# The edge tensor product with 248 product columns in two chunks of 128, a ring of three product buffers and a later scatter

**Trace summary.** One profiled execution on the slowest core, in us unless ns is written; L12 is line 12 of the kernel. 1 busy time (PEld: TensorE's weight loads), 2 busy tenths in 40 slices (PEclk: granted clock), 3 DMA queues, 4 the chain that ended last, 5 costly groups with the idle time before them and its releaser, 6 DMA issues.

```text
span 13523.5 us, 219508 instructions
## 1 busy us (share of the span) xinstructions
PE 7706.8 (57%) x36858; PEld 5690.1 (42%) x36858; DVE 5139.7 (38%) x13938; ACT 5429.8 (40%) x19055; POOL 9188.7 (68%) x9404
## 2 busy tenths in 40 slices
PE   4666666666666666668999998344444442222225
PEld 2333334333334333337888887333333341111114
DVE  2111111111111111113333333555555558888885
ACT  3333333333333333332333332455555534444442
POOL 6777776777776777775777773666666637777663
PEclk9999999999999999999999999999999985555555
DMA  2222222333332222221111111333333324444442
GB/s 58 53 53 53 53 52 48 54 54 53 53 53 48 53 53 53 53 52 18 16 16 16 16 16 27 93 88 87 87 88 88 87 53 109 106 107 107 105 107 58
DMA packets 1580345, 825.74 MB, mean 61 GB/s; under 512 B 1037408, under 2 KB 1483974, under 8 KB 1579269
## 3 DMA queue, kind: packets, MB, share of 16 engines
q1 hardware_dynamic: 1279621, 593.61, 17.6%
q0 software_dynamic: 300672, 231.52, 10.2%
HBM read 598.58 MB, written 225.35 MB: 61 GB/s over the span
## 4 chain that ended last, share of the span: by engine, by line
POOL 28%; issue 24%; DVE 17%; PE 13%; DMA 7%; DVEq 5%; ACT 3%; POOLq 1%; ACTq 0%; SPq 0%
POOL rows L1027 28%; DVE msg L809 4%; DVE arena L801 4%; PE psum L1258 4%; DMA rows<-tab,idx 3%; DVEq L432 3%; DMA rows<-tab_tp,idx 2%; PE psum L1279 2%; PE psum L1249 2%; PE psum L1233 2%; ACT dist L1064 1%; PE psum L1371 1%; DMA idx<-in_src 1%; DVE arena L632 1%; DVE arena L647 1%
## 5 line engine op out<-in xcount | busy, mean ns | idle before, releaser
L1027 POOL DMA_INDIRECT rows<-tab,idx x4698 | 4438.3, 945 | 1608.7 <-issue 1545.0
L1064 ACT ACTIVATE dist<-iota,rel 128x64 f32<-128x64 f32 (+1 forms) x9396 | 2644.6, 344 | 404.8 <-DVE off L414 236.0
L1279 PE MATMUL psum<-onehot,rows 128*33 128x64 f32 x9396 | 1325.0, 312 | 2301.5 <-DMA rows<-tab,idx 1326.9
L1027 POOL DMA_INDIRECT arena<-tab_kv,idx x1566 | 1555.0, 993 | 1154.5 <-issue 395.3
L1279 PEld LDWEIGHTS psum<-onehot,rows 128*33 128x33 f32 x9396 | 959.5, 167 | 3172.6 <-issue 3106.4
L1027 POOL DMA_INDIRECT rows<-tab_cv,idx x1566 | 1548.0, 989 | 811.9 <-issue 375.1
L1027 POOL DMA_INDIRECT rows<-tab_tp,idx x1566 | 1643.2, 1049 | 575.8 <-issue 431.2
L441 DVE TENSOR_TENSOR acc<-acc,psum 33x64 f32 (+2 forms) x2610 | 557.0, 213 | 3705.6 <-PE psum L1279 3685.8
L1069 ACT ACTIVATE onehot<-dist,one 128x192 f32<-128x192 f32 (+1 forms) x3132 | 1507.2, 481 | 747.7 <-PE psum L1427 437.6
L1321 PE MATMUL psum<-onehot,arena 128*96 128x64 f32 x9396 | 1640.6, 371 | 148.0 <-DVE arena L532 146.3
L1321 PEld LDWEIGHTS psum<-onehot,arena 128*96 128x96 f32 x9396 | 1542.9, 278 | 249.5 <-issue 136.0
(11 more groups left out here) (193 smaller groups left out, 7382.8 us busy)
## 6 DMA issues: line engine op xcount, KB each, us to landing
tab_w<-arena SPq DMA_DIRECT2D x522, 384.0 KB
arena<-tab_w SPq DMA_DIRECT2D x522, 384.0 KB, 3.2
arena<-tab_dst SPq DMA_DIRECT2D x522, 192.0 KB
rows<-tab,idx POOLq DMA_INDIRECT x4698
arena<-in_feat SPq DMA_DIRECT2D x522, 48.0 KB
rows<-tab_tp,idx POOLq DMA_INDIRECT x1566, 2.4
arena<-tab_kv,idx POOLq DMA_INDIRECT x1566, 2.9
rows<-tab_cv,idx POOLq DMA_INDIRECT x1566
```

The lines of the kernel that those rows point to most:

```text
L1027: pool.indirect_dma_start(into[:, u, j, 0:width], None, source[:, :], bass.IndirectOffsetOnAxis(ap=idx[:, u, j:j + 1], axis=0)).then_inc(p ...
L1064: ins = A.activation(dist[:, j * width:(j + 1) * width], iota[:, 0:width], ACT.Square, bias=rel[:, bass.ds(it * ring + u, 1), j])
L1279: ins = M.matmul(psum[0:D + 1, u % 2, 0:W], rows[:, u, j, 0:D + 1], onehot[:, u, j, :], start=(j == 0), stop=(j == T - 1))
```

**Timings so far.**

| | before |
|---|---|
| time, median of 3 runs | 13454.6 us (13435.03 to 13466.95) |
| the profiled execution's own time | 13525.3 us |
| its span in the profile | 13523.5 us |
| busy over the span | PE 57%, PEld 42%, DVE 38%, ACT 40%, POOL 68% |
| 6500 to 8000 us: PE busy | 472.78 + 475.93 + 476.39 us |
| 6500 to 8000 us: POOL busy | 388.16 + 388.15 + 387.55 us |
| 6500 to 8000 us: granted TensorE clock | 1.00 |

**Task.**

```python
src = node_irreps[edge_index[0]]
feats = {0: src[:, :M][:, :, None], 1: src[:, M:].reshape(E, M, 3)}   # M = 8
sh = {0: sh0, 1: sh1, 2: sh2}
COMBOS = [(0, 0, 0), (0, 1, 1), (1, 0, 1), (1, 1, 0), (1, 1, 1), (2, 1, 1)]
for idx, (le, ln, lo) in enumerate(COMBOS):
    base = jnp.einsum('ijk,ei,emj->emk', CG[le, ln, lo], sh[le], feats[ln])
    msg[lo] = msg[lo] + jnp.einsum('io,eik->eok', W[idx], base)
agg0 = jax.ops.segment_sum(msg[0].reshape(E, M), tgt, num_segments=N)
agg1 = jax.ops.segment_sum(msg[1].reshape(E, 3 * M), tgt, num_segments=N)
```

**Patch.** The 5 coefficients of `sh2` are multiplied only with the 24 features that they meet: 4 x 32 + 5 x 24 = 248 columns in place of 288, in two multiplies. The columns lie in two chunks of 128, the last 8 of the second held at zero. There are three product buffers, the scatter of a supertile is one turn slot behind its multiply, the copy two, the fold three and the add to the accumulator four. The window columns for the adds are read into registers at the start of each loop turn, and the tables of coefficients are laid out to match.

```diff
-        prod = part(LN, 2 * T * SHK * D).rearrange("p (a t k) -> p a t k", a=2, t=T)
-        fold_in = part(LN + 1728, 2 * T * W, 96).rearrange("p (a n) -> p a n", a=2)
+        prod = part(LN + 4638, C * T * 2 * P).rearrange("p (a t k) -> p a t k", a=C, t=T)
+        fold_in = part(LN + 6942, 4 * W).rearrange("p (a n) -> p a n", a=2)
...
             marks["tp"] = node.n
+            dve.wait_ge(dst_stored, 32)
+            step(V.memset(prod[:, :, :, 248:256], 0.0))
             before_pass(D)
...
-                dve.wait_ge(tp["scattered"], g - 1 + U)
-                V.tensor_tensor(prod[:, u % 2, :, :].rearrange("p t (j f) -> p t j f", j=SHK),
-                                rows[:, u, :, 0:D].unsqueeze(2).to_broadcast([P, T, SHK, D]),
-                                sh[:, u, :, :].unsqueeze(3).to_broadcast([P, T, SHK, D]),
+                dve.wait_ge(tp["scattered"], g - 2 + U)
+                V.tensor_tensor(prod[:, u % C, :, 0:P].rearrange("p t (j f) -> p t j f", j=4),
+                                rows[:, u, :, 0:D].unsqueeze(2).to_broadcast([P, T, 4, D]),
+                                sh[:, u, :, 0:4].unsqueeze(3).to_broadcast([P, T, 4, D]), ALU.mult)
+                V.tensor_tensor(prod[:, u % C, :, P:248].rearrange("p t (j f) -> p t j f", j=5),
+                                rows[:, u, :, DH:D].unsqueeze(2).to_broadcast([P, T, 5, D - DH]),
+                                sh[:, u, :, 4:SHK].unsqueeze(3).to_broadcast([P, T, 5, D - DH]),
                                 ALU.mult).then_inc(tp["prod_ready"], 1)
 
             def tp_turn(here, before):
+                columns = lagging_columns(here, before, off, 4, U, NP)
                 for u in range(U):
                     if a := back(here, before, u, 0):
                         multiply(*a)
-                    if a := back(here, before, u, 3):
-                        add_window(tp, D, "folded", 2, 2, *a)
+                    if a := back(here, before, u, 4):
+                        add_window(tp, D, "folded", 2, 2, *a, columns[u])
...
             def tp_turn(here, before):
                 for u in range(U):
-                    if a := back(here, before, u, 0):
-                        make_onehot(tp, *a, U, 0, W, onehot[:, u, :, :])
-                    if a := back(here, before, u, 1):
+                    if a := back(here, before, u, 2):
                         g, slot = number(a[0], a[2]), a[2]
                         act.wait_ge(tp["scattered"], g + 1 + U)
                         act.wait_ge(tp["folded"], g + 1)
-                        A.activation(fold_in[:, slot % 2, :], psum[0:96, slot % 2, 0:3 * W],
+                        A.activation(fold_in[:, slot % 2, :], psum[:, slot % 2, 0:2 * W],
                                      ACT.Copy).then_inc(tp["fold_copied"], 1)
+                    if a := back(here, before, u, 0):
+                        make_onehot(tp, *a, U, 0, W, onehot[:, u, :, :])
...
-                    if a := back(here, before, u, 2):
+                    if a := back(here, before, u, 3):
...
-                        for c in range(3):
+                        for c in range(2):
                             ins = M.matmul(psum[0:D, 2 + s % 2, 0:W], w_fold[:, c, :],
-                                           fold_in[:, s % 2, c * W:(c + 1) * W], start=(c == 0), stop=(c == 2))
+                                           fold_in[:, s % 2, c * W:(c + 1) * W], start=(c == 0), stop=(c == 1))
                         ins.then_inc(tp["folded"], 1)
-                    if a := back(here, before, u, 0):
+                    if a := back(here, before, u, 1):
...
-                        for c in range(3):
+                        for c in range(2):
                             for j in range(T):
-                                ins = M.matmul(psum[0:96, s % 2, c * W:(c + 1) * W],
-                                               prod[:, s % 2, j, c * 96:(c + 1) * 96],
+                                ins = M.matmul(psum[:, s % 2, c * W:(c + 1) * W], prod[:, s % C, j, c * P:(c + 1) * P],
                                                onehot[:, s, j, :], start=(j == 0), stop=(j == T - 1))
                         ins.then_inc(tp["scattered"], 1)
```

More of the change, by code:

```diff
@@ L160, in build @@
         merge = sb("merge", [P, 2, ATS])
-        w_fold = sb("w_fold", [96, 3, D])
+        w_fold = sb("w_fold", [P, 2, D])
         w_qkv = sb("w_qkv", [D, 3, D])
@@ L190, in build @@
         prev = part(LN + 6824, S)
[L191 to L199, removed]
-        prod = part(LN, 2 * T * SHK * D).rearrange("p (a t k) -> p a t k", a=2, t=T)
-        fold_in = part(LN + 1728, 2 * T * W, 96).rearrange("p (a n) -> p a n", a=2)
+        lent = part(LN + 7346, 1200)
+        cg = lent[:, 0:384].rearrange("r (c i o) -> r c i o", c=2, i=6)
+        w_exp = lent[:, 384:768].rearrange("r (c i o) -> r c i o", c=2, i=6)
+        sel8 = lent[0:8, 768:1024].rearrange("r (c e) -> r c e", c=2)
+        w_l1 = lent[0:8, 1024:1072].rearrange("r (k o) -> r k o", k=6)
+        si_mask = lent[0:D, 1072:1136].rearrange("r (i o) -> r i o", i=2)
+        si_exp = lent[0:D, 1136:1200].rearrange("r (i o) -> r i o", i=2)
+        masked = part(LN + 8560, P)
+        prod = part(LN + 4638, C * T * 2 * P).rearrange("p (a t k) -> p a t k", a=C, t=T)
+        fold_in = part(LN + 6942, 4 * W).rearrange("p (a n) -> p a n", a=2)
         line = part(0, ST, HB)
@@ L292, in build @@
             (flat(X), dram_nodes(t["x"])),
-            (ident[:, :], t["c_ident"]), (cg[:, :, :, :], t["c_cg"]), (sel8[:, :], t["c_sel"]),
+            (ident[:, :], t["c_ident"]), (cg[:, :, :, :], t["c_cg"]), (sel8[:, :, :], t["c_sel"]),
             (si_mask[:, :, :], t["c_si"][0:D, 0:2, :]), (cv_fold[:, :], t["c_si"][:, 2, :]),
@@ L361, in _ @@
             dve.wait_ge(spread_w, 1)
-            for w_rows, r, k, bank in ((w_exp, 96, 6, 0), (si_exp, D, 2, 1)):
-                got = psum[0:r, bank, 0:8 * k].rearrange("r (k o) -> r k o", k=k)
+            for w_rows, r, k, bank, at_col in ((w_exp[:, 0, :, :], P, 6, 0, 0), (w_exp[:, 1, :, :], P, 6, 0, 64),
+                                               (si_exp, D, 2, 1, 0)):
+                got = psum[0:r, bank, at_col:at_col + 8 * k].rearrange("r (k o) -> r k o", k=k)
                 step(V.tensor_copy(w_rows[:, :, 0:8], got))
@@ L371, in _ @@
             settle()
-            for c in range(3):
-                step(V.tensor_tensor(cg[:, c, :, :], cg[:, c, :, :], w_exp[:, :, :], ALU.mult))
+            for c in range(2):
+                step(V.tensor_tensor(cg[:, c, :, :], cg[:, c, :, :], w_exp[:, c, :, :], ALU.mult))
             step(V.tensor_tensor(si_mask[:, :, :], si_mask[:, :, :], si_exp[:, :, :], ALU.mult))
             settle()
-            for c in range(3):
+            for c in range(2):
                 step(V.tensor_reduce(w_fold[:, c, :], cg[:, c, :, :].rearrange("r i o -> r o i"), AX, ALU.add))
@@ L432, in lagging_columns @@
                 _, found = nc.values_load_multi_w_load_instructions(
-                    column[0:1, bass.ds(at_first, n)], engines=[mybir.EngineType.DVE], min_val=0, max_val=largest)
+                    column[0:1, bass.ds(at_first, n)], engines=[mybir.EngineType.DVE], min_val=0, max_val=largest,
+                    skip_runtime_bounds_check_because="the columns are clamped to the accumulator where they are written")
                 return [None] * skip + list(found)
@@ L1222, in _ @@
             pe.wait_ge(loaded, 16 * len(loads))
-            M.matmul(psum[0:96, 0, 0:48], sel8[:, :], w_l1[:, :, :].rearrange("i k o -> i (k o)"),
-                     start=True, stop=True)
-            M.matmul(psum[0:D, 1, 0:16], sel8[:, 0:D], si[:, :, :].rearrange("i k o -> i (k o)"),
+            for c in range(2):
+                M.matmul(psum[:, 0, 64 * c:64 * c + 48], sel8[:, c, :], w_l1[:, :, :].rearrange("i k o -> i (k o)"),
+                         start=True, stop=True)
+            M.matmul(psum[0:D, 1, 0:16], sel8[:, 0, 0:D], si[:, :, :].rearrange("i k o -> i (k o)"),
                      start=True, stop=True).then_inc(spread_w, 1)
@@ L1489, in qmat @@
         return (-1j) ** n * q
-    cg = np.zeros((96, 3, 6, D), np.float32)
+    cg = np.zeros((P, 2, 6, D), np.float32)
     first = (0, 1, 4)
@@ L1502, in _coupling @@
                         outs = slice(0, 8) if lo == 0 else slice(8 + k, D, 3)
-                        cg[32 * (j % 3) + f, j // 3, mix, outs] = c[a, b, k]
+                        row = 32 * j + f if j < 4 else 24 * (j - 4) + f - 8
+                        cg[row, int(j >= 4), mix, outs] = c[a, b, k]
     si = np.zeros((CVM, 3, D), np.float32)
@@ L1512, in _coupling @@
         si[8 + m:D:3, 1, 8 + m::3] = 8 ** -0.5
-    sel = np.zeros((8, 96), np.float32)
-    for r in range(96):
+    sel = np.zeros((8, 2, P), np.float32)
+    for r in range(P):
         f = r % D
-        sel[f if f < 8 else (f - 8) // 3, r] = 1.0
+        sel[f if f < 8 else (f - 8) // 3, 0, r] = 1.0
```

(2 more changed lines are left out.)

**After the run.** The kernel now needs 2.5% less time.

| | before | changed |
|---|---|---|
| time, median | 13455.24 us (4 runs, 13435.03 to 13466.95) | 13122.46 us (4 runs, 13119.35 to 13123.13) |
| ratio, 95% interval | | 0.9754 (0.9737 to 0.9771) |
| span of the profiled execution | 13523.5 us | 13121.3 us |
| tensor-product stage, first to last gather | 2119.3 us | 1993.0 us |
| attention stage, first to last gather | 2526.2 us | 2387.7 us |

The change is faster by 2.5%. The stage that it is about gives 126 us of the 402 us by which the two profiled spans differ; the attention stage gives 138 and the last stage 133, although the diff above leaves their work as it was. The three propagation passes and the gaps between stages agree within 3 us each. The profiled execution of the kernel before took 70 us more than its median (13525.3 against 13455.24), so the stages' differences add up to more than the 333 us between the medians.

What follows compares the result with a forecast made beforehand. The prediction took GpSimd's gathers to bound the tensor-product stage. About half of their 180 us excess would go, 80 to 90 us, against a few microseconds added by the deeper pipeline: 13375 us, between 13290 and 13470.

Steps and rivals of the forecast that it cites:

- Where the change acts: The tensor-product stage, the only place where the prediction looked for an effect; likeliest total 13375 us.
- What bounds the tensor-product stage: Tensor-product stage: GpSimd's gathers fill the time alone, 4.08 us a supertile; TensorE's smaller work by itself worth almost nothing.
- TensorE's new time: Tensor-product stage: scatter and fold instructions together 2.3 + 0.6 = 2.9 us a supertile, from 0.19 us an instruction at 128 columns.
- the deeper pipeline's end: End of the tensor-product stage: the deeper pipeline adds a few microseconds.
- The collision of gather and multiply: Tensor-product stage: a gather beginning just after a multiply waits for its end; with two multiplies some 0.4 us, not 0.8.
- half of 180 us: Tensor-product stage: gathers' excess over 0.94 us each, about 180 us over 522 supertiles; about half goes, 80 to 90 us.
- The timed size of that part: Whole kernel: 80 to 90 us less from shorter gather collisions in the tensor-product stage, likeliest time 13375 us.

**Why the prediction was wrong.**

The change took 333 us off (13455 to 13122, ratio 0.9754); forecast were 80 us, and the range ended at 13290.

- **Where the change acts: missed, and the main cause of the outcome.** The prediction took the tensor-product stage for the only place. But the change also adds the argument `skip_runtime_bounds_check_because` in `lagging_columns`, the function with which VectorE reads the window columns into registers and which the attention stage and the last stage call as well. It drops a range check, a register operation of 183 ns and an assertion of 23 ns, for each of the 1048 columns that these two stages read. The checks came 0.28 us apart on VectorE's sequencer at the start of a loop turn, and in the turn read from the trace VectorE was idle meanwhile. They stood on the path: 524 x 0.28 = 147 us in each stage, by the spacing. The page of the kernel before had the line that reads the columns at 3% of the chain that ended last. With this one line alone added to the kernel before, the time fell by 256 us (ratio 0.9808, 0.9791 to 0.9824), attention from 2526 to 2389 us and the last stage from 2202 to 2078. With the line taken out of the changed kernel, both went back (2528 and 2210 us) and 84 us of gain were left (ratio 0.9938). Both runs were made on a chip on which the kernel before took 13497 us.
- **What bounds the tensor-product stage: held.** It was said that GpSimd's gathers set the pace and that TensorE's smaller work is worth almost nothing. With all of TensorE's saving kept and the two multiplies made one again (a kernel that leaves 32 of its 288 columns out of the sums), the stage took 2089 us, against 1993 with two and 2105 to 2119 with the code of before. In the traces of these kernels the stage's length less the gathers' busy time is 476 us each time, so TensorE's saving gave the gathers no time.
- **TensorE's new time: mis-sized, without effect.** Estimated were 2.9 us a supertile. It was 3.4: the scatter instruction at 128 columns took 1110.7 / 4720 = 0.235 us of busy time, not 0.19. The few microseconds allowed for the deeper pipeline's end did not show either: from the stage's last gather to the next stage's first it was 183.3 us before and 183.7 after.
- **The collision of gather and multiply: mechanism held, number of collisions missed.** It was said that a gather caught behind a multiply waits for its end, that it can get in between two, that a collision would cost 0.4 us in place of 0.8, and that half of 180 us would go. In the stretch from 6500 to 8000 us a long gather went from 1.79 to 1.30 us, so from 0.85 to 0.36 us over the 0.94 us of a free one, as forecast. But there were also fewer: over the whole stage 107 of 1566 gathers took more than 1.0 us, in place of 195, and the gathers' busy time fell by 126 us (1643.2 to 1517.0), not by 80 to 90. With the multiply split alone 179 still did, and the stage took 2017 us, 103 less than in the trace of before. Why fewer are caught with the rest of the change was not tested.
- **The timed size of that part: near the forecast, partly by luck.** Without the line in the shared function the change is worth 0.6%, which on the 13455 us gives 13372, next to the forecast of 13375. But in the traces this stage alone gave 128 us, where the timed runs gave 84 for the whole kernel. The difference comes from the executions that were profiled: that of the kernel before took 29 us more than its median on the chip of these runs, that of this kernel 8 us less than its own, and in its trace the later stages took 9 us more than before. So two departures, fewer collisions than forecast and a timed gain below that of the traces, offset each other. How many gathers were long in the timed runs is not to be seen; in two traces of the same code for this stage it was 195 and 179, and the stage's times were 14 us apart.

The Trainium skill, "SBUF — State Buffer", section "Who interferes with whom", says that a VectorE instruction with two SBUF inputs contends with a GpSimd instruction that reads SBUF, and in "SBUF: two separate sides" that whichever starts first has the shared ports for the whole instruction. The traces agree in part: the multiply has two SBUF inputs, the gather reads its indices from SBUF, and a caught gather ended 0.81 to 0.83 us after the end of one multiply, whether that lasted 1.06 or 0.56 us. They differ where the gather starts first: in the kernel before a multiply that began 0.03 us after a gather of 0.94 us still took 1.06 us, and none in the stage took more than 1.13. That it is this port is not shown by the runs.

**What to carry to other kernels.**

Look up every caller of a shared function that a diff touches before deciding where the change acts: here a line that read like bookkeeping was worth three times the redesign in the title (256 us against 84 by the timed runs). The range check of a register load cost sequencer time for each value; it counted at the turn's start of the two later stages, and it cost nothing in the tensor-product stage, where VectorE waits for gathers anyway (1991 us with the checks, 1993 without). Where GpSimd's indirect DMAs set the pace, try shorter instructions on VectorE: a caught gather waited for the one multiply that it met, never for two, and cutting the multiply in two was worth 63 us by the timed runs. That the same holds for other instructions than this multiply was not tested.

**What the runs showed of the hardware.**

- The range check of one register value took 183 + 23 ns of records and 0.28 us of the sequencer's time from one to the next. The load itself took 0.82 us in the turns shown and about 2.07 us for the attention stage's columns, and was the same without the checks.
- Whether an indirect DMA is caught depends on hundredths of a microsecond: in the kernel before, of those that started up to 0.03 us after a multiply's start none of 75 was, at 0.04 and 0.05 us 23 of 45 were, and from 0.06 to 0.19 us all 122.
- In all six traces the tensor-product stage, from first to last gather, took 476 us more than the busy time of its 1566 gathers; the differences between the traces, up to 128 us, were in the gathers' own length.
- In the traces of the changed kernel without the line and of the one with one multiply, the granted clock reads 0.50 (the level of 1.2 GHz) over the span, against 0.91 in the others; yet from 6500 to 8000 us a scatter matmul took 426 ns with one multiply at 0.50 as in the changed kernel at 1.00 (2.4 GHz). One timed run of the changed kernel reads 0.50 too and took 13122.23 us, where the three at 0.91 took 13119.35 to 13123.13. That column alone is no evidence of a slower TensorE here.
